# Single-chunk output regions and thirteen stores in a tail of normalised scores

## The diff under test

The output buffer is laid out as thirteen regions: two halves of chunk 0 (256 columns), chunks 1 to 10, and one region of chunks 11 and 12 (618 columns). The row stride of a region is rounded up to a multiple of 64 elements (256 bytes), which alters only the last one, 640 elements for 618; before, a row of the last region was 1642 elements (6568 bytes). ScalarE scales and stores regions 1, 4, 7 and 10, VectorE scales the other nine and SyncE stores them, each when its region is scaled.

```diff
+LINE = 64
-        groups = [range(0, 1), range(1, 3), range(3, 6), range(6, 9), range(9, CHUNKS)]
-        by_act = groups[-1]
-        groups_dve = groups[:-1]
+        half = WIDTH // 2
+        pieces = [slice(0, half), slice(half, WIDTH)] + [cols_of(c) for c in range(1, CHUNKS - 2)]
+        pieces.append(slice((CHUNKS - 2) * WIDTH, SIDE_ITEMS))
+        by_act = [n for n in range(len(pieces)) if n % 3 == 1]
+        by_dve = [n for n in range(len(pieces)) if n % 3 != 1]
+        row_of = [-(-(of.stop - of.start) // LINE) * LINE for of in pieces]
+        starts_of = [P * sum(row_of[:n]) for n in range(len(pieces) + 1)]
...
+        def piece_of(n):
+            cols = pieces[n]
+            rows = out[starts_of[n]:starts_of[n + 1]].rearrange("(p c) -> p c", p=P)
+            return rows[:, 0:cols.stop - cols.start]
+        def chunk_cols(cols):
+            return [(c, slice(max(cols.start, c * WIDTH), min(cols.stop, (c + 1) * WIDTH)))
+                    for c in range(cols.start // WIDTH, -(-cols.stop // WIDTH))]
...
-            for g in groups_dve:
-                sp.wait_ge(scaled_dve, g.stop)
-                sp.dma_start(piece_of(g), logits[:, cols_of_group(g)]).then_inc(stored_sp, 16)
-            sp.wait_ge(stored_sp, 16 * len(groups_dve))
+            for n, piece in enumerate(by_dve):
+                sp.wait_ge(scaled_dve, n + 1)
+                sp.dma_start(piece_of(piece), logits[:, pieces[piece]]).then_inc(stored_sp, 16)
+            sp.wait_ge(stored_sp, 16 * len(by_dve))
...
-            for c in by_act:
-                p = logits[:, cols_of(c)]
-                nc.scalar.activation(p, p, ACT.Copy, scale=chunk_scale[:, c:c + 1]).then_inc(scaled_act, 1)
-            act.wait_ge(scaled_act, len(by_act))
-            act.dma_start(piece_of(by_act), logits[:, cols_of_group(by_act)]).then_inc(stored_act, 16)
-            act.wait_ge(stored_act, 16)
+            for n, piece in enumerate(by_act):
+                for c, cols in chunk_cols(pieces[piece]):
+                    made = nc.scalar.activation(logits[:, cols], logits[:, cols], ACT.Copy,
+                                                scale=chunk_scale[:, c:c + 1])
+                made.then_inc(scaled_act, 1)
+                act.wait_ge(scaled_act, n + 1)
+                act.dma_start(piece_of(piece), logits[:, pieces[piece]]).then_inc(stored_act, 16)
+            act.wait_ge(stored_act, 16 * len(by_act))
...
-            for c in range(by_act.start):
-                p = logits[:, cols_of(c)]
-                nc.vector.tensor_scalar(p, p, chunk_scale[:, c:c + 1], None, ALU.mult).then_inc(scaled_dve, 1)
+            for piece in by_dve:
+                for c, cols in chunk_cols(pieces[piece]):
+                    made = nc.vector.tensor_scalar(logits[:, cols], logits[:, cols], chunk_scale[:, c:c + 1], None,
+                                                   ALU.mult)
+                made.then_inc(scaled_dve, 1)
```

More of the change, by code:

```diff
@@ L204, in cols_of @@
             return slice(c * WIDTH, c * WIDTH + widths[c])
-        groups = [range(0, 1), range(1, 3), range(3, 6), range(6, 9), range(9, CHUNKS)]
-        by_act = groups[-1]
-        groups_dve = groups[:-1]
[L212 to L219, removed]
+        half = WIDTH // 2
[5 more added lines that the diff above has]
+        starts_of = [P * sum(row_of[:n]) for n in range(len(pieces) + 1)]
+        assert starts_of[-1] <= out.shape[0]
+        def piece_of(n):
[5 more added lines that the diff above has]
+                    for c in range(cols.start // WIDTH, -(-cols.stop // WIDTH))]
         block = ctx.enter_context(nc.Block())
@@ L733, in _ @@
                              stop=True).then_inc(sum_crossed, 1)
-    return pieces
+    return [(of, start, row) for of, start, row in zip(pieces, starts_of, row_of)]
 def kernel(r_last_memory, r_all_memory, r_mask, L0_rec_item_matrix_transpose, L0_rec_We, L0_rec_Ue, L0_rec_Ve):
@@ L774 @@
             for name, a in maps[0].items()}
-    out = nc.dram_tensor("probs_out", (P * (ITEMS // SIDES),), F32, kind="ExternalOutput").ap()
-    groups = attention_rank(nc, out=out, **args)
+    out = nc.dram_tensor("probs_out", (P * (ITEMS // SIDES + 2 * LINE),), F32, kind="ExternalOutput").ap()
+    pieces = attention_rank(nc, out=out, **args)
     result = run_bass_kernel_spmd(nc, maps, core_ids=list(range(CORES)))
-    lanes = [np.concatenate([r["probs_out"][P * g.start:P * g.stop].reshape(SIDES, rows, g.stop - g.start)
-                             for g in groups], axis=2) for r in result.results]
+    lanes = [np.concatenate([r["probs_out"][start:start + P * row].reshape(SIDES, rows, row)[..., :of.stop - of.start]
+                             for of, start, row in pieces], axis=2) for r in result.results]
     return np.concatenate([np.concatenate([l[s] for s in range(SIDES)], axis=1) for l in lanes], axis=0)
```

## What the kernel has to compute

```python
q = last_memory @ We.T
k = jnp.einsum('bsh,ih->bsi', all_memory, Ue)
score = jnp.einsum('bsh,h->bs', jnp.tanh(q[:, None, :] + k), Ve[0])
attn = jax.nn.softmax(score, axis=1)
ctx = jnp.einsum('bs,bsh->bh', attn, all_memory)
logits = jnp.concatenate([ctx, last_memory], axis=1) @ item_matrix_transpose
logits = logits.at[rows, mask].set(-1000000000.0)
return jax.nn.softmax(logits, axis=1)
```

## Baseline

| what | before |
|---|---|
| median of 3 runs | 411.12 us |
| the profiled execution's own time | 411.85 us |
| its span, slowest core (core 1) | 410.0 us |
| spans of the 8 cores | 408.6 to 410.0 us |
| TensorE busy (matmul) | 380.8 us, 93% |
| share of the chain that ended last: TensorE, DMA, VectorE, ScalarE | 85%, 10%, 2%, 1% |
| HBM written over the span | 4.81 MB |

### Its profile

One profiled execution on the slowest core, in us unless ns is written; L12 is line 12 of the kernel. 1 busy time (PEld: TensorE's weight loads), 2 busy tenths in 40 slices (PEclk: granted clock), 3 DMA queues, 4 the chain that ended last, 5 costly groups with the idle time before them and its releaser, 6 DMA issues.

```text
span 410.0 us, 6255 instructions; the slowest of 8 cores (408.6 to 410.0 us)
## 1 busy us (share of the span) xinstructions
PE 380.8 (93%) x2020; PEld 318.1 (78%) x2020; DVE 280.3 (68%) x842; ACT 239.2 (58%) x581; POOL 88.1 (21%) x104
## 2 busy tenths in 40 slices
PE   0999999999999999999999999999999999999930
PEld 0999797997997979979979799799799894333210
DVE  1379777787787786886886858859969988222250
ACT  3377575675775766866856668668657764122230
POOL 3073011011122113232211313212414331000000
PEclk9999999999999999999999999999999999999985
DMA  7999799999733632337346372374484569999938
GB/s 168 322 330 266 229 289 320 325 286 328 256 132 125 202 126 56 107 129 216 105 142 200 117 247 87 123 237 126 136 254 120 188 183 288 310 338 344 329 103 250
DMA packets 19457, 86.48 MB, mean 211 GB/s; under 512 B 5568, under 2 KB 7776, under 8 KB 13024
## 3 DMA queue, kind: packets, MB, share of 16 engines
q1 hardware_dynamic: 16368, 81.75, 62.7%
q0 software_dynamic: 2384, 3.23, 3.5%
q10 hardware_dynamic: 672, 1.10, 1.1%
HBM read 81.26 MB, written 4.81 MB: 210 GB/s over the span
## 4 chain that ended last, share of the span: by engine, by line
PE 85%; DMA 10%; DVE 2%; ACT 1%; issue 0%; DVEq 0%; SPq 0%
PE k_ps L660 69%; PE logit_ps L689 13%; DMA items<-items_l 8%; DMA ue_raw<-ue_l 2%; PE score_ps L672 2%; PE logit_ps L699 1%; DVE logits L639 1%; DVE x L536 1%; ACT logits L475 0%; ACT x_hi L385 0%; DVE logits L616 0%; ACT ue_hi L437 0%; DVE neg_max L528 0%; ACT attn L410 0%; PE score_ps L732 0%
## 5 line engine op out<-in xcount | busy, mean ns | idle before, releaser
L660 PE MATMUL k_ps<-x_hi,ue_hi 128*128 128x400 f32 x512 | 177.8, 347 | 10.6 <-ACT x_hi L385 10.6
L660 PE MATMUL k_ps<-x_lo,ue_hi 128*128 128x400 f32 x512 | 177.2, 346 | 0.0
L660 PE MATMUL k_ps<-x_hi,ue_lo 128*128 128x400 f32 x512 | 177.1, 346 | 0.0
L422 ACT ACTIVATE th<-k_ps,q_t 128x200 f32<-128x200 f32 x256 | 92.3, 421 | 63.5 <-PE k_ps L660 63.4
L660 PEld LDWEIGHTS k_ps<-x_hi,ue_hi 128*128 128x128 f32 x512 | 96.5, 189 | 18.8 <-ACT ue_hi L437 10.6
L519 DVE SCALAR_TENSOR_TENSOR weighted<-th,ve,weighted 128x400 f32<-128x400 f32 x96 | 62.1, 647 | 56.4 <-ACT weighted L431 41.2
L660 PEld LDWEIGHTS k_ps<-x_hi,ue_lo 128*128 128x128 f32 x512 | 97.1, 190 | 0.0
L660 PEld LDWEIGHTS k_ps<-x_lo,ue_hi 128*128 128x128 f32 x512 | 96.5, 188 | 0.0
L345 POOL DMA_INDIRECT mask_bias<-masked_const,where x50 | 51.2, 1024 | 184.5 <-DMA mask_bias<-masked_const,where 178.4
L689 PE MATMUL logit_ps<-items,cat 128*64 128x512 f32 (+1 forms) x416 | 87.4, 570 | 2.3 <-DMA items<-items_l 1.9
L536 DVE CUSTOM_DVE_ANT_0 x<-x,attn 128x200 f32<-128x200 f32 x256 | 83.2, 380 | 0.7 <-ACT attn L410 0.6
(11 more groups left out here) (62 smaller groups left out, 148.5 us busy)
## 6 DMA issues: line engine op xcount, KB each, us to landing
items<-items_l SPq DMA_DIRECT2D x48, 1024.0 KB, 12.9
x<-x_l SPq DMA_DIRECT2D x31, 800.0 KB, 5.6
mask_bias<-logits POOLq DMA_DIRECT2D x1, 1562.5 KB, 16.7
mask_now<-mask_bias POOLq DMA_DIRECT2D x12, 128.0 KB, 3.2
probs_out<-logits SPq DMA_DIRECT2D x2, 768.0 KB, 9.1
we_raw<-we_l SPq DMA_DIRECT2D x1, 1024.0 KB, 11.6
items<-items_end SPq DMA_DIRECT2D x4, 212.0 KB, 17.2
probs_out<-logits ACTq DMA_DIRECT2D x1, 821.0 KB, 7.7
```

The lines of the kernel that those rows point to most:

```text
L422: made = nc.scalar.activation(th[:, m, cols], k_ps[:, m, cols], ACT.Tanh, bias=q_t[:, m, row:row + 1])
L660: made = nc.tensor.matmul(k_ps[:, m, 0:COLS], weights[:, k, w], moving[:, k], start=(k == 0 and n == 0), stop=(k == KT - 1 and n == 2))
```

## Measured

About level: a run takes 0.4% less time than it did.

| | before | after |
|---|---|---|
| median, same chip | 411.03 us (7 runs) | 409.38 us |
| ratio, with 95% interval | | 0.996 (0.9948 to 0.9972) |
| the profiled execution's own time | 411.85 us | 409.98 us |
| its span, slowest core | 410.0 us (core 1) | 408.1 us (core 5) |
| factor known to end of span, mean of 8 cores | 13.45 us | 11.17 us |

The kernel is 1.65 us faster, or 0.4%. A few executions fall into a slower state (one of the seven after, 437.37 us), and all ratios compare the others. The last row of the table is worked out from the timelines: from the end of the instruction that makes `chunk_scale` (396.61 us on core 1 before, 397.31 on core 5 after) to the end of the core's span. I call this stretch the tail; it holds the scaling, the stores and the wait for their landing.

What follows compares the result with a forecast made beforehand. The prediction took the DMA engines to bound the kernel where the change acts. From 411.1 us it took 0.2 for the earlier first store and 0.9 for the rate, giving 410.0 us, range 408.4 to 411.9.

Steps and rivals of the forecast that it cites:

- The DMA transfers bound the tail: After the last factor at 396.6 us, DMA engines bound the kernel: about 3.2 MB between 398.0 and 408.5 us.
- The slow stretch: In the stores from 403 us, 231 GB/s against 391 from 399 us, while ScalarE's 6568-byte rows are in flight.
- Half of 1.9 us: Rate of the stores: 370 GB/s throughout would gain 1.9 us; half, 0.9, was counted, as shared memory may be the limit.
- The first store starts 0.2 us earlier: At the start of the stores: the first begins after 256 columns and not 512, so data start 0.2 us earlier.
- Issues cost nothing and stay in VectorE's pace: Store issues on SyncE: nine at about 0.35 us each fit into VectorE's pace and cost nothing.
- Short rows do not hurt: In the stores: 2048-byte rows, at 0.089 us each or 23 GB/s per engine, are as fast as long ones at best.
- The way to a slower end: In the stores: 1664 row packets for 640 cost more, giving 412.8 us; chance of over 0.3% slower 0.13.

Runs made afterwards that it cites:

- strides of 1648 and 1664 elements: Kernel before with its five stores, only the last region's row stride changed from 1642: 1648 gave 411.14 us, ratio 0.9976; 1664 gave 410.37 us, ratio 0.995.

## Looking back

### Why the prediction was right

The main cause of the measured outcome, 1.65 us less, is the padding: rows of the last output region now begin on multiples of 256 bytes. With the five old stores kept and only that region's stride raised from 1642 to 1664 elements, the time was 0.995 and in a second measurement 0.9943 of the kernel before; the whole change gave 0.996 and 0.9965. With the changed kernel's thirteen stores kept and ten elements added to the stride of every region, so that most rows begin off whole lines of 64 bytes, it was 1.0147. The tail below is the time from the factor to the end of the core's span, in the mean of the 8 cores of one profile; the kernel before was profiled once, and the two kernels profiled twice have tails that differ by at most 0.17 us.

- *The DMA transfers bound the tail.* Right. The DMA share stayed at 1.03 to 1.04 in the kernel after, VectorE was done 6 us before the data, and the end moved with the rate.
- *The slow stretch comes from the 6568-byte rows of ScalarE's store.* Right, and shown by the padding alone. The sum can be made from two rates of the runs: with all cores storing, whole rows of 2 KB move at about 380 GB/s per core, and at about 190 when most of them begin off whole lines. Before, 0.84 of 3.2 MB were such rows: 0.84 / 190 - 0.84 / 380 is 2.2 us. The tail was 13.45 us before and 11.30 and 11.27 with the padding alone: 2.2 us less. The whole kernel became 1.8 and 2.4 us faster by it.
- *Half of 1.9 us, since shared memory may be the limit whatever the layout.* This term of the sum was mis-sized: 0.9 us was counted, and the tail shows 2.2. Sharing did not take half of the gain: with whole rows of 2 KB all eight cores hold about 380 GB/s at once, and with rows off whole lines two neighbours fall to about 190 each.
- *The first store starts 0.2 us earlier.* It did by 0.13 us, and it is worth nothing that shows: the changed kernel and the padding alone have tails of 11.34 and 11.27 us on the same chip.
- *Issues cost nothing and stay in VectorE's pace.* The first half held, the second did not. The nine issues on SyncE stretched over 7.31 us, up to 1.29 us each and not 0.35, and the last began 3 us after VectorE was done, but the DMA engines were full meanwhile.
- *Short rows do not hurt.* Right: 374 to 388 GB/s once the stores are under way. They do not help either: with the padding alone the long rows moved at 335 to 422 GB/s, and the tail was as long. The way to a slower end, 1.9 us for 1664 row packets in place of 640, did not come; its price of 0.03 us a packet was a guess that no row of the trace supports.

The forecast of 410.0 us is as near to the measured 409.38 as it is partly by luck: the tail shrank by 2.3 us in the profiles, twice what was forecast, and the time by only 1.65. In the profiles the slowest core had its factor at 397.3 us after and at 396.6 before, while the mean core had it at 395.2 and 395.8. The stretch before the tail has the same instructions in both kernels. That the early cores' stores delay the late cores' last loads does not fit the profile after: the loads of its slowest core had landed by 393 us, and the first store of any core was issued at 393.4, if the spans of the cores began together. Whether the late factor is chance between executions stays open.

What makes such rows slow is open in one point too. Where rows begin off whole lines in these kernels, neighbouring rows can also share a line, as nothing or only 40 bytes lie between them, and no run separates the two.

The Trainium skill, page "DMA: Bandwidth & Descriptors", section "How a descriptor splits into AXI transactions", says that a descriptor is split into transactions of 256 bytes, and that the first transaction of one which does not start on a multiple of 256 begins at the boundary below and fetches bytes that are not used. By that a 2048-byte row off such a multiple would be nine transactions for eight, an estimated eighth more. The gap between strides of 1648 and 1664 elements goes that way, but the traces show twice the time for such rows once both neighbours store, and none lost on a core whose neighbour does not store (378 GB/s). The measurement decides: most of the loss shows only when two neighbours store at once.

### What to carry to other kernels

When stores bound the end of a kernel, look at the byte stride of each row in the output before the number or size of the stores: pad it to a multiple of 256 bytes, and let the host cut it. In the trace of the kernel before the sign was a stretch in which the DMA share stayed at 1 while GB/s fell from 391 to 231, with whole rows slowed beside those off whole lines. Here a split from five into thirteen stores brought nothing that shows (tails of 11.34 and 11.27 us on one chip).

### What the runs showed of the hardware

- Rows off whole lines cost what two neighbouring cores share, and hardly the DMA engines of one core. With most rows of every region off whole lines, core 2 moved 378 GB/s while core 3 was not storing, though the six other cores were; together they fell to 189 and 193; core 3 rose to 353 when core 2 was done. The other pairs (0 and 1, 4 and 5, 6 and 7) showed the same pattern, less sharply at both ends, so the limit of such writes looks like one of about 380 GB/s for a pair of cores. For whole rows a pair moved twice that and more: 2 x 374 to 388 GB/s with rows of 2 KB, and 406 and 422 side by side in one pair with long rows. The times of two cores are set side by side here as if both spans began together, which the traces do not prove.
- The Trainium skill, page "HBM Reference", section "Specifications (TRN2)", says that the two cores of a domain share its bandwidth and gives about 358 GB/s as the share of a core. That neighbours share agrees with the pairs above; the share was higher here, 374 to 388 GB/s for whole rows of 2 KB while both neighbours stored.
- A tenth of the bytes is enough: a last region without padding, 0.32 of 3.2 MB, made the tail 1.2 us longer.
- An issue on SyncE took about 0.35 us in the kernel before, with four stores in its queue, and 0.36 to 1.29 us in the kernel after, with nine of mostly 256 KB; the four on ScalarE stayed at 0.34 to 0.36. That the longer ones wait for earlier stores to drain is likely but was not tried.
